# Aggregation over wide steps: two edge tiles for each block of nodes, summed in PSUM before one addition

### Which function is being tuned?

```python
x = x_in                                            # 12500 x 256; E = 200000
enh = x + 0.1 * query_emb
Q, K, V = ((enh @ W + b).reshape(N, H, D) for W, b in ((Wq, bq), (Wk, bk), (Wv, bv)))   # H = 4, D = 64
mod_k = K[src] + 0.2 * rel_w[edge_relations][:, None, :]
scores = einsum('ehd,ehd->eh', Q[dst], mod_k) / D ** 0.5
ex = exp(scores - segment_max(scores, dst)[dst])
w = ex / segment_sum(ex, dst)[dst]
agg = segment_sum(w[:, :, None] * V[src], dst)      # the sum that the change acts on
out = where(deg > 0, agg, V).reshape(N, 256) @ Wo + bo + x
out = layernorm(out) * gamma + beta
# then a second, gated graph layer over the same edges, and two layer norms
```

### What was edited?

For layer 0 `build_steps` makes a second set of tables, for pairs of tiles (256 edges) merged with blocks: 896 wide steps in 224 groups of four. `aggregate` goes by these. For each wide step TensorE runs two matmuls, one per tile of the pair, which accumulate in the same PSUM region, and VectorE adds the result once. A group thus needs eight one-hot matrices; ScalarE makes five of them and VectorE three, the latter for two groups at a time, between the additions of every odd group. The relative nodes are written to HBM and loaded back at the start of the aggregation. The edge scores keep the old steps; there the ring of one-hot matrices goes from three buffers to two, and `build_steps` for layer 0 has two PSUM buffers for its fills instead of four.

```diff
@@ constants
+PAIR_RING = TERM_RING // 2
-HOTS = 3
+HOTS = 2
+PT = 2 * P
+WIDE_C = -(-(2 * TG + NB - 1) // P)
+WIDE_S = WIDE_C * P
+WIDE_G = WIDE_S // U
+WIDE_Q = WIDE_G // 4
...
@@ new helpers
+def wide_row_of(table, g, n=1):
+
+    at = (g % WIDE_Q) * n
+    return table[g // WIDE_Q * 32:g // WIDE_Q * 32 + 1, at:at + n]
+
+
+def wide_blocks_of(nc, eng, places, g):
+
+
+    return nc.values_load_multi_w_load_instructions(
+        wide_row_of(places, g, U), engines=[eng.engine], min_val=0, max_val=NB - 1,
+        skip_runtime_bounds_check_because="the merged order of pairs and blocks ends at the last block")[1]
+
+
+def pairs_of(nc, eng, slots, g):
+
+
+    return nc.values_load_multi_w_load_instructions(
+        wide_row_of(slots, g, U), engines=[eng.engine], min_val=0, max_val=PAIR_RING - 1,
+        skip_runtime_bounds_check_because="the numbers were cut to the ring's size")[1]
...
@@ build_steps, layer 0, sync
+            full_q = E // PT - (WIDE_C - 1) * P
+            last_e = E - ((WIDE_C - 1) * P + full_q) * PT
+            sp.wait_ge(wide_pads, 1)
+            sp.dma_start(wide_node[:, 0:WIDE_C - 1, :], t["dst"][0:(WIDE_C - 1) * P * PT].rearrange("(c q e) -> q c e", q=P, e=PT)).then_inc(wide_in, 16)
+            sp.dma_start(wide_node[0:full_q, WIDE_C - 1, :],
+                         t["dst"][(WIDE_C - 1) * P * PT:((WIDE_C - 1) * P + full_q) * PT].rearrange("(q e) -> q e", e=PT)).then_inc(wide_in, 16)
+            sp.dma_start(wide_node[full_q:full_q + 1, WIDE_C - 1, 0:last_e], t["dst"][E - last_e:E].rearrange("(q e) -> q e", q=1)).then_inc(wide_in, 16)
...
+            sp.wait_ge(wide_local_set, 1)
+            sp.dma_start(t["wide_local_in"], wide_local.rearrange("e h c s -> e (h c s)")).then_inc(stored, 16)
...
@@ build_steps, layer 0, vector
+                step(dve.tensor_scalar(wide_last[:, :], wide_node[:, :, PT - 1], 7, None, ALU.logical_shift_right))
+                step(dve.tensor_scalar(wide_end[:, :, 1], wide_last[:, :], partition[:, 0:1], None, ALU.add))
+                step(dve.tensor_scalar(wide_end[:, 1:WIDE_C, 0], wide_end[:, 0:WIDE_C - 1, 1], -float(P), None, ALU.add))
+                dve.tensor_tensor(wide_before.rearrange("q c k s -> q (c k) s"), t["iota"][:, :].unsqueeze(1).broadcast_to([P, 2 * WIDE_C, P]),
+                                  wide_end[:, :, :].rearrange("q c k -> q (c k)").unsqueeze(2).broadcast_to([P, 2 * WIDE_C, P]), ALU.is_gt)\
+                    .then_inc(wide_before_ready, 1)
+                dve.tensor_copy(wide_node[:, :, :].bitcast(fp32), wide_node[:, :, :]).then_inc(wide_node_set, 1)
...
+                dve.wait_ge(wide_tile_ready, 1)
+                for j in range(2):
+                    chunks = range(j * 4, min(WIDE_C, j * 4 + 4))
+                    for k in range(2):
+                        step(dve.tensor_scalar(wide_hit[:, chunks[0]:chunks[-1] + 1, k, :], ps_wide[j][:, 0:len(chunks), :], partition[:, k:k + 1], None, ALU.is_equal))
+                    step(dve.scalar_tensor_tensor(wide_row[:, chunks[0]:chunks[-1] + 1, :], t["iota"][:, :].unsqueeze(1).broadcast_to([P, len(chunks), P]),
+                                                  float(P), ps_wide[j][:, 0:len(chunks), :], ALU.add, ALU.subtract))
+                dve.sem_inc(wide_hit_ready, 1)
+                along = wide_row[:, :, :].rearrange("p c s -> p (c s)")
+                for quarter in range(4):
+                    step(dve.tensor_copy(t["wide_places"][32 * quarter:32 * quarter + 1, :],
+                                         along[32 * quarter:32 * quarter + 1, quarter * WIDE_S // 4:(quarter + 1) * WIDE_S // 4]))
+                step(dve.tensor_tensor(t["wide_slots"][:, :], wide_id[:, :], t["wide_places"][:, :], ALU.subtract))
+                step(dve.tensor_scalar(t["wide_needs"][:, :], t["wide_slots"][:, U - 1::U], 2 * TG - 1, 1, ALU.min, ALU.add))
+                step(dve.tensor_scalar(t["wide_slots"][:, :], t["wide_slots"][:, :], PAIR_RING - 1, None, ALU.bitwise_and))
+                step(dve.tensor_tensor(wide_ends_at[:, :], wide_end[:, :, 1], tile_base[:, 0:WIDE_C], ALU.add))
+                dve.tensor_tensor(wide_diag[:, :, :], t["ident"][:, 1::2].unsqueeze(1).broadcast_to([P, WIDE_C, P // 2]),
+                                  wide_ends_at[:, :].unsqueeze(2).broadcast_to([P, WIDE_C, P // 2]), ALU.mult).then_inc(wide_diag_set, 1)
+                for n, (h, chunks) in enumerate(wide_fills):
+                    dve.wait_ge(wide_val_ready, n + 1)
+                    dve.scalar_tensor_tensor(wide_local[:, h, chunks[0]:chunks[-1] + 1, :], wide_row[:, chunks[0]:chunks[-1] + 1, :], -float(P),
+                                             ps_wide[n % 2][:, 0:len(chunks), :], ALU.mult, ALU.add).then_inc(wide_val_left, 1)
+                dve.wait_ge(wide_val_left, len(wide_fills))
+                dve.sem_inc(wide_local_set, 1)
...
@@ build_steps, layer 0, tensor
+                pe.wait_ge(wide_before_ready, 1)
+                for j in range(2):
+                    chunks = range(j * 4, min(WIDE_C, j * 4 + 4))
+                    for k in range(2):
+                        last = nc.tensor.matmul(ps_wide[j][:, 0:len(chunks), :], t["ones_h"][:, :],
+                                                wide_before[:, chunks[0]:chunks[-1] + 1, k, :], start=(k == 0), stop=(k == 1))
+                last.then_inc(wide_tile_ready, 1)
...
+                pe.wait_ge(wide_hit_ready, 1)
+                pe.wait_ge(wide_node_set, 1)
+                for n, (h, chunks) in enumerate(wide_fills):
+                    if n >= 2:
+                        pe.wait_ge(wide_val_left, n - 1)
+                    for c in chunks:
+                        near = [c - 1, c] if c else [c]
+                        for a in near:
+                            last = nc.tensor.matmul(ps_wide[n % 2][:, c - chunks[0], :], wide_node[:, a, h * P:(h + 1) * P].bitcast(fp32),
+                                                    wide_hit[:, c, a - c + 1, :], start=(a == near[0]), stop=(a == c))
+                    last.then_inc(wide_val_ready, 1)
...
@@ aggregate
+        M = 2 * U
+        BY_ACT = 5
+        BY_DVE = M - BY_ACT
         tab = t["node_tab"]
-        hot = [sb(f"a_hot{u}", [P, U, P]) for u in range(4)]
-        far = [sb(f"a_far{u}", [P, U, P], bf16) for u in range(3)]
+        hot = [sb(f"a_hot{u}", [P, M, P]) for u in range(2)]
+        hot += [t["keys"][1][:, u * M * P:(u + 1) * M * P].bitcast(fp32).rearrange("p (m e) -> p m e", e=P) for u in range(2)]
+        far = [sb(f"a_far{u}", [P, BY_ACT, P], bf16) for u in range(3)]
         terms = sb("a_terms", [P, TERM_RING * AW])
+        local = t["keys"][0][:, 0:2 * WIDE_S].bitcast(fp32).rearrange("p (h s) -> p h s", h=2)
         ps_sum = [ctx.enter_context(nc.psum_tensor(f"ps_sum{u}", [P, U, 512], fp32)) for u in range(2)]
         rows_in, weighed = [sem(f"a_rows_in{u}") for u in range(TERM_GROUPS)], sem("a_weighed")
         far_ready, hot_ready, summed, added = sem("a_far_ready"), sem("a_hot_ready"), sem("a_summed"), sem("a_added")
-        iota_put, last_hot = sem("a_iota_put"), sem("a_last_hot")
+        iota_put, dve_hot, local_in = sem("a_iota_put"), sem("a_dve_hot"), sem("a_local_in")
         ps_iota = ps_sum[1][:, U - 1, 512 - P:512]
-
-        def by_act(g):
-
-            return U - g % 2
         block = ctx.enter_context(nc.Block())
+
+        def number(g, m):
+
+            return local[:, m % 2, g * U + m // 2:g * U + m // 2 + 1]
 
         @block.sync
         def _(sp):
+            sp.dma_start(local.rearrange("e h s -> e (h s)"), t["wide_local_in"]).then_inc(local_in, 16)
             for j in range(TG):
                 if j >= TERM_GROUPS:
-                    end = sp.value_load(t["ends0"][0:1, j - TERM_GROUPS:j - TERM_GROUPS + 1], min_val=U, max_val=S)
+                    end = sp.value_load(t["wide_ends"][0:1, j - TERM_GROUPS:j - TERM_GROUPS + 1], min_val=2, max_val=WIDE_S)
                     sp.wait_ge(added, end)
                 at = j % TERM_GROUPS * U * AW
                 sp.dma_start(terms[:, at:at + U * AW].rearrange("p (pair w) -> p pair w", pair=2),
@@ -1228,72 +1355,76 @@
             def measure(g):
                 if g >= 3:
                     act.wait_ge(hot_ready, g - 2)
-                for k in range(by_act(g)):
-                    at = g * U + k
-                    last = nc.scalar.activation(far[g % 3][:, k, :], t["iota"][:, :], ACT.Abs, scale=-1.0, bias=t["local0"][:, at:at + 1])
+                for m in range(BY_ACT):
+                    last = nc.scalar.activation(far[g % 3][:, m, :], t["iota"][:, :], ACT.Abs, scale=-1.0, bias=number(g, m))
                 last.then_inc(far_ready, 1)
 
             def encode(g):
                 if g >= 4:
                     act.wait_ge(summed, g - 3)
                 act.wait_ge(far_ready, g + 1)
```

(145 more changed lines are left out.)

### What did one profiled run look like?

How to read it: one execution, slowest core, us unless ns; L and a number is a source line. 1 busy time by engine, 2 the same in 40 slices (tenths; PEclk the granted TensorE clock), 3 DMA queues, 4 the chain that set the end, 5 groups by cost and what they waited for, 6 DMA issues and landing times. The chain is left out here.

```text
span 5886.7 us, 90032 instructions
## 1 busy us (share of the span) xinstructions
PE 4431.2 (75%) x15674; PEld 2855.0 (48%) x15674; DVE 4502.7 (76%) x10491; ACT 2474.0 (42%) x5619; POOL 4020.0 (68%) x3908
## 2 busy tenths in 40 slices
PE   9978788887778877289999979966666666666662
PEld 5555555555555554266666644434334343433341
DVE  7969999999999987778888879955555555555557
ACT  2233443433434333277777747732222222222223
POOL 0057777777777776488888835567777777777772
PEclk9988888888888888699999989977777777777776
DMA  7779999999999998077777723355555566555654
GB/s 243 234 233 318 317 317 315 320 307 311 314 309 318 315 328 273 0 237 238 238 234 237 237 77 102 97 153 166 165 163 165 165 166 165 164 165 163 165 165 140
DMA packets 616263, 1286.12 MB, mean 218 GB/s; under 512 B 97960, under 2 KB 199816, under 8 KB 615390
## 3 DMA queue, kind: packets, MB, share of 16 engines
q0 software_dynamic: 199136, 621.61, 35.8%
q1 hardware_dynamic: 345405, 541.38, 27.9%
q10 hardware_dynamic: 71170, 117.38, 6.6%
HBM read 989.96 MB, written 290.03 MB: 217 GB/s over the span
## 5 line engine op out<-in xcount | busy, mean ns | idle before, releaser
L1678 POOL DMA_INDIRECT t_rows<-xj_rows,other x1540 | 1471.5, 956 | 485.5 <-issue 456.9
L1793 PE MATMUL ps_xsum<-t_rows,t_att 128*128 x3328 | 1243.1, 528 | 698.3 <-DVE t_att L1746 698.2
L1793 PEld LDWEIGHTS ps_xsum<-t_rows,t_att 128*128 128x128 f32 x3328 | 754.5, 253 | 1187.9 <-issue 887.7
L1746 DVE SCALAR_TENSOR_TENSOR t_att<-iota,local,t_att 128x128 f32<-128x128 f32 x1664 | 578.9, 348 | 914.2 <-ACT t_att L1712 909.7
L1712 ACT ACTIVATE t_att<-t_att,t_rows 128x128 f32<-128x128 f32 x1664 | 531.2, 389 | 1398.3 <-SPq L1659 1385.9
L943 PE MATMUL ps_q<-node_tab,hot 128*128 x3328 | 1061.8, 474 | 1.1 <-DVE s_prod L914 0.6
L804 POOL DMA_INDIRECT s_rows<-kv_rows,other x782 | 744.9, 953 | 261.3 <-issue 225.3
L804 POOL DMA_INDIRECT s_rows<-vk_rows,other x782 | 743.7, 951 | 238.7 <-issue 238.7
L1295 PE MATMUL ps_sum<-a_terms,a_hot 128*128 x3328 | 830.7, 393 | 70.2 <-DVE node_tab L1273 44.5
L943 PEld LDWEIGHTS ps_q<-node_tab,hot 128*128 128x128 f32 x3328 | 735.6, 232 | 275.2 <-DVE s_prod L914 109.0
L1223 POOL TENSOR_TENSOR a_terms<-a_terms,score 128x1040 f32<-128x1040 f32 x391 | 748.6, 1929 | 141.0 <-DMA a_terms<-v_edges 127.8
(11 more groups left out here) (272 smaller groups left out, 4218.2 us busy)
## 6 DMA issues: line engine op xcount, KB each, us to landing
v_edges<-s_rows SPq DMA_DIRECT2D x782, 260.0 KB, 4.3
a_terms<-v_edges SPq DMA_DIRECT2D x391, 520.0 KB, 4.3
t_att<-a_rows ACTq DMA_DIRECT2D x416, 256.0 KB, 3.4
t_rows<-xj_rows SPq DMA_DIRECT2D x3072, 1.0 KB
kv_rows<-kv_out SPq DMA_DIRECT2D x97, 260.0 KB, 2.2
vk_rows<-kv_out SPq DMA_DIRECT2D x194, 130.0 KB, 2.2
t_rows<-xj_rows,other POOLq DMA_INDIRECT x1540
n_v<-kv_rows SPq DMA_DIRECT2D x97, 130.0 KB, 2.7
```

The costliest lines, as they stand in the source:

```text
L1678: pool.indirect_dma_start(out=rows[:, at:at + XW], out_offset=None, in_=t["xj_rows"], in_offset=bass.IndirectOffsetOnAxis(ap=t["other1"][: ...
L1746: dve.scalar_tensor_tensor(w, t["iota"][:, :], t["local1"][:, g * U + k:g * U + k + 1], w, ALU.is_equal, ALU.mult)\
L1793: nc.tensor.matmul(ps_sum[g % 4][:, k, :], att[g % ATT_RING][:, k, :], xj[k], start=True, stop=True)\
```

### What were the times without the change?

| | us |
|---|---|
| time, median of 3 (5889.65 to 5892.05) | 5890.64 |
| the profiled execution: its own time | 5888.46 |
| its span in the trace | 5886.7 |
| aggregation, first to last addition | 2515.1 to 3401.3 |
| TensorE busy, whole span | 4431.2 (75%) |
| VectorE busy, whole span | 4502.7 (76%) |
| ScalarE busy, whole span | 2474.0 (42%) |
| GpSimd busy, whole span | 4020.0 (68%) |

### What did the forecast say?

The prediction took TensorE to set the aggregation's pace, with VectorE close behind. From 5890.6 us it took off 16 us for the aggregation and added 22 us for the step tables: 5897 us, range 5860 to 5932.

### Did it help?

The kernel now needs 1.3% less time.

The kernel takes 5808.01 us (median of 4, 5806.72 to 5813.65) against 5890.16 us for the one before, measured alongside: a ratio of 0.9865, 95% interval 0.9851 to 0.9878. That is 82 us faster, where 5897 us was forecast. The profiled execution took 5813.65 us, its span 5811.8 us.

A forecast was written before the change was run, and what follows sets the result against it.

The forecast's parts named there:

- the gap called sequencer work: Aggregation, between TensorE's groups: its sequencer loads slots and waits, 0.3 us before, perhaps 0.4 us for each of 224 groups.
- TensorE's own work: Aggregation: 1,792 matmuls instead of 1,664 at 0.433 us, 776 us instead of 721; 3.47 us a group.
- the forecast for the stage: Aggregation: 224 x (3.47 + 0.4) = 867 us, plus 3 us for odd groups, 870 us, 16 us less.
- VectorE's odd group: Aggregation: four additions and six matrices take 3.8 us, above 4 with waits, reaching past TensorE's next group; 3 us added.
- The tables: Step tables before the edge scores: paid for in series by hits, row, comparison, cast, copies and four fills; 22 us.
- the hits and the row: Step tables: two hits over 1,792 instead of 1,664 columns (3.94 us for those of before) and a 2 us row.
- The four fills: Step tables before the edge scores: four fills of about 1 to 3 us each with their wait.
- Two buffers instead of three in the edge scores: Edge scores: going from three buffers to two was thought to cost nothing.
- The way to the other side: Aggregation: eight operands cost the sequencer nothing more, VectorE stays clear; group 3.47 + 0.3 us, stage 844 us, kernel 5869 us.

### Why was the prediction wrong?

**The main cause.** Before, VectorE set the pace of the aggregation, and TensorE stood still between its groups until VectorE had added the products of the group two back, which lay in the same half of PSUM. The change leaves 896 additions of 0.42 us where there were 1,664, VectorE falls from about 2.1 us per four matmuls to about 2.5 us per eight ((2.97 + 2.00)/2), and TensorE runs without a gap: 32 passes (16 matmuls) in 7.01 us. The steady part goes from 887 to 787 us. The number that shows the cause: in the kernel before, with the additions cut to a quarter of their columns and every instruction of TensorE unchanged, the stage fell from 887 to 762 us and the kernel took 5768 us instead of 5893 us. Two waits lay close together there. VectorE's own sequence took 4.20 us for two groups, as a kernel with a finer hand-off showed (5884 us), and the loop through the two halves of PSUM took 4.24 us: 1.61 us of weight loads, 0.5 us until VectorE starts, 2.0 us of additions and 0.12 us back.

**The step that failed: the gap called sequencer work.** The forecast took TensorE as the engine that sets the pace. It read the 0.3 us between TensorE's groups as work of its sequencer (the part that loads registers and issues instructions): loading slots and preparing operands. It kept this gap for each of the 224 groups that were left and enlarged it to 0.4 us, 90 us in all. The gap was a wait for VectorE, and in the kernel after it is zero. It can be read in the timeline before, which holds both engines:

```profile
3002.43 1.35 DVE L1273 TENSOR_TENSOR node_tab<-node_tab,ps_sum 128x260 f32 x3 [0.23 <-DVE node_tab L1273]
...
3003.46 2.71 PE L1295 MATMUL ps_sum<-a_terms,a_hot 128*128 x10 [0.22 <-DVE node_tab L1273]
...
3003.95 1.39 DVE L1273 TENSOR_TENSOR node_tab<-node_tab,ps_sum 128x260 f32 x3
```

The group of additions of 3003.95 ends at 3005.34, and the weight loads of the next TensorE group start at 3005.46, 0.12 us later; the two additions of 3002.43 that end a group are done at about 3003.3 and TensorE's group starts at 3003.43. So it is throughout: in 413 of 414 groups the first weight load starts 0.12 us behind the last addition two groups back. The group I had called unhindered (3003.43 to 3005.46) was hindered like the rest. The word "issue" beside the weight loads had misled me: the profile shows no releaser for them, but the matmuls behind them name VectorE. With eight matmuls per group the preparation of eight operands is hidden.

**TensorE's own work** was sized right: 0.433 us a matmul forecast, 2 x 0.219 = 0.438 us measured; 224 x 8 x 0.438 = 785 us. The 83 us between the forecast for the stage (870) and the measured 787 are the 90 us of gaps and the 3 us for VectorE's odd groups, less some 10 us by which TensorE's own work was put too low.

**VectorE's odd group** (four additions and all six one-hot matrices of two groups) was forecast at 3.8 us and above 4 with its waits, reaching past TensorE's next group. It takes 2.97 us. Back-to-back records on VectorE overlap where neither waits for the other: an addition and two comparisons start 0.86 us apart as a set, while their durations add up to 0.41 + 2 x 0.34 = 1.09 us. The mechanism itself is real, and near: the group has about 0.1 us to spare. With three more comparisons per group on VectorE the odd group came to 3.75 us, and the kernel to 5887 us, 79 us more.

**The tables** were forecast at 22 us in series and came to 16.2 us. The terms were not sized right. The forecast took the hits and the row over 1,792 columns each. The wide tables have 896 columns, so both hits together took 2.8 us and the row 1.24 us. The four fills (matmuls that spread the relative nodes over the steps) with their waits took 6.4 us, within their 1 to 3 us each. A term was missing: `build_steps` has two PSUM buffers for its fills instead of four, and the fills of the old tables took 2.1 us longer. TensorE now waits 0.2 to 0.3 us for VectorE's result before three of them, which is part of it.

**The start of the aggregation** had no term. From the stage's first instruction to the first addition it is 4.1 us longer. ScalarE waits 5.1 us there for the relative nodes to be loaded back, but its first matrices are ready at 2530.0 us, 4 us before TensorE starts. So that wait isn't the cause; GpSimd's first product starts 8.5 us into the stage instead of 7.8, which is 0.6 us of the 4.1. TensorE's first group is released by GpSimd, as before, and now needs two of its products of 1.9 us instead of one; then it runs sixteen passes instead of eight before the first addition.

**Two buffers instead of three in the edge scores** were forecast to cost nothing. Edge scores and softmax together are 4.1 us longer, of 2155, in one trace of each. Whether the missing buffer does that was not tried, so its cause stays open.

**The way to the other side** was named, at 5869 us, if the operands cost nothing more and VectorE stayed clear. It still kept 0.3 us per group for the sequencer, 67 us in all, so that the range ended at 5860 us, 52 us above the measured time. Without these 67 us its sum would have been 5802 us.

**The three one-hot matrices on VectorE** are not part of the gain. With seven of eight on ScalarE the kernel took 5809 us, against 5808 us with five of eight.

The Trainium skill, in "Perfetto Trace Analysis" (Optimization Strategy), says that consistent bubbles on the engine that should be saturated can mean that there isn't enough SBUF or PSUM for the next tile. Taken alone, that sentence would lead to a finer or deeper PSUM ring. This case's runs agree only in small part: with the same eight banks handed over by twos the kernel before gained 0.15% (5884 against 5893 us), because the engine that empties them had almost no time left (it waited for TensorE 5.7 us in 500), and with less work for that engine it gained 2.1% (5768 us).

The Trainium skill, in "Perfetto Trace Analysis" (Matmuls), also advises to rotate independent matmul groups through PSUM banks so that one's evacuation overlaps the next's matmuls. The kernel does so before and after. The trace agrees with the advice once the evacuation is the shorter part: 32 passes without a gap in the kernel after.

### What carries over to other kernels?

Before you give a regular gap on the busiest engine a cause of its own, lay the other engine's last instruction beside the start of every group; if the start follows it by a constant (here 0.12 us), the gap is that engine's and shrinks with its work. Here TensorE was 94% and VectorE 88% busy, with two buffers passed to and fro, and the pace was that of VectorE's whole chain, its own waits included, and not that of the engine with the higher share. When an accumulation can be moved into PSUM, what it saves is VectorE's additions (1,664 became 896); what it costs is more matmuls (1,792 instead of 1,664) and further tables. One long group in two on the other engine can bring the wait back even when that engine is 79% busy.

### What did the runs show of the hardware?

- Preparing dynamic operands for eight matmuls (four slot loads, eight addresses, a threshold) is hidden behind sixteen passes (3.5 us), gap zero; four were hidden too: with additions of 65 columns 15 groups of eight passes followed the group before them without a gap, and nearly all others started 0.12 us behind an addition.
- Records of consecutive VectorE instructions overlap by about 0.08 us each: two comparisons of 0.34 us show as 0.60 us, and three as 0.86 us. Additions that each wait by a semaphore for the one before don't: two of 0.42 us show as 0.88 us.
- An addition of 65 columns takes 0.22 us and one of 260 columns 0.42 us: 0.20 us for 195 columns, 0.001 us a column, so that about 0.16 us of either does not depend on the width.
- TensorE's granted clock was 1.00 from 2540 to 3320 us in the kernel after and from 2650 to 3404 us before (0.97 from 2508 to 2650 us), so next to nothing of the gain in this stage is the clock's.
